# Another order of steps for two woven streams in an eight-core graph-attention kernel

### Which function is being tuned?

```python
h = jnp.maximum(_layernorm(x, axis=-1), 0.0)
x = x + _L0_gnn_ref(h, adj, Wq, Wk, Wv, Wo)      # 8 masked heads of width 32, relu, @ Wo
h = jnp.maximum(_layernorm(x, axis=-1), 0.0)
x = x + _L1_gnn_ref(h, adj, ...)                 # three layers, each:
#   scores = leaky_relu(si[:, None] + sj[None, :] + b, 0.2), masked softmax, agg = attn @ x
#   h = layernorm(x + agg) * g1 + beta1
#   x = layernorm(h + gelu(h @ W1 + b1) @ W2 + b2) * g2 + beta2      (W1 is 256 x 1024)
h = jnp.maximum(_layernorm(x, axis=-1), 0.0)
x = x + _L2_gnn_ref(h, adj, ...)                 # scores = (h W' A) (h W')^T, masked softmax, elu
h = jnp.maximum(_layernorm(x, axis=-1), 0.0)
x = x + _L3_gnn_ref(h, adj, ...)                 # rank-one scores as in L1, @ W, elu
```

### What was edited?

`ORDER` is replaced by another sequence of the same 378 digits (181 for each stream, 16 for the heads), for every engine alike. VectorE waits for the tiles of scores up to 48 (stream 0) or 64 (stream 1) ahead of the norm that writes `XN[s]`, which lies where the stacked queries of the last two groups were.

```diff
-ORDER = ("20222202222220202220000210000100111010110001100111011010110100100010000000000001",
-         "11001110010111100101011010010101010000000101100100010001011100010100010110011101",
-         "11111101000111011101100101011011001011001000000101101010010010000111010001011011",
-         "00111111111000110001110111101111101011111110011000010101010010010011010101011000",
-         "1111011101101011010110010110100010000100101100111011111111")
+ORDER = ("22200222202022022022200201000100011101000001110100111100011011000100011000000100",
+         "11000110110111100011101010010101000010000100110000000101000100101100001000010111",
+         "11011110111010010010110110000111111011100011000111011001000001000101011010110110",
+         "01011111011110110101111101111111101010111101100100010010011010010011010101000110",
+         "1110111110101011011100100101100010000100011110010111111111")
...
                     dve.wait_ge(x1_ready[s], 2)
                     statistics(s, 1, X[s])
                     yield
+                    dve.wait_ge(sT_ps, LAST_TILE if s else LAST_TILE - TILES)
                     norm(s, 1, X[s], XN[s])
```

### What did one profiled run look like?

How to read it: one execution, slowest core, us unless ns; L and a number is a source line. 1 busy time by engine, 2 the same in 40 slices (tenths; PEclk the granted TensorE clock), 3 DMA queues, 4 the chain that set the end, 5 groups by cost and what they waited for, 6 DMA issues and landing times.

```text
span 507.4 us, 7979 instructions; the slowest of 8 cores (494.6 to 507.4 us)
## 1 busy us (share of the span) xinstructions
PE 413.4 (81%) x2830; PEld 252.3 (50%) x2830; DVE 382.2 (75%) x982; ACT 265.3 (52%) x470; POOL 192.6 (38%) x169
## 2 busy tenths in 40 slices
PE   7677897488884768977988888898898989878775
PEld 6224332133333655644755665574575644556464
DVE  3869569986779988289389289469659368689877
ACT  2345475273655354537736925934944554444672
POOL 3323117711403335575455544646647510001110
PEclk9779899598997589999999999999999999999889
DMA  7768989740102000000000000000000000000002
GB/s 216 239 154 242 191 164 237 138 145 1 32 1 63 0 3 0 1 0 1 1 1 2 0 1 2 1 1 1 1 2 0 1 1 0 2 0 1 3 0 84
DMA packets 22263, 24.52 MB, mean 48 GB/s; under 512 B 6224, under 2 KB 17744, under 8 KB 21968
## 3 DMA queue, kind: packets, MB, share of 16 engines
q1 hardware_dynamic: 17744, 20.60, 13.9%
q0 software_dynamic: 4480, 3.41, 5.1%
HBM read 24.27 MB, written 3.15 MB: 54 GB/s over the span
## 4 chain that ended last, share of the span: by engine, by line
DVE 36%; PE 35%; ACT 13%; issue 10%; DMA 2%; POOL 1%; SPq 1%; ACTq 0%; DVEq 0%
PE Y L788 5%; ACT arena L1183 3%; PE U L380 3%; PE G L380 3%; PE G L382 3%; PE U L382 3%; PE U L381 3%; PE G L381 3%; PE U L767 2%; DVE arena L1486 2%; DMA x<-in_x 2%; ACT probs L1153 2%; DVE hT_lo L1278 2%; PE U L770 2%; ACT probs L1142 2%
## 5 line engine op out<-in xcount | busy, mean ns | idle before, releaser
L693 POOL TENSOR_TENSOR arena<-arena 128x512 f16<-128x512 f32 x48 | 60.0, 1253 | 61.6 <-ACT arena L1183 61.6
L1183 ACT ACTIVATE arena<-U,b_col 128x512 f32<-128x512 f32 x96 | 60.7, 685 | 42.7 <-PE Y L382 26.2
L380 PE MATMUL U<-hT_hi,weights_hi 128*128 128x512 f16 x128 | 50.3, 393 | 26.8 <-DVE hT_lo L1278 10.1
L368 POOL TENSOR_TENSOR rstd<-ve,minus_half 128x4 f32<-128x4 f32 x20 | 22.2, 1109 | 112.9 <-DVE mean_neg L498 112.9
L1094 ACT ACTIVATE arena<-U 128x512 f32<-128x512 f32 x64 | 35.6, 597 | 35.9 <-PE U L770 35.9
L1421 DVE TENSOR_TENSOR arena<-P,arena 128x512 f16<-128x512 f32 x40 | 27.4, 685 | 34.9 <-ACT arena L1163 34.8
L380 PE MATMUL Y<-weights_hi,arena 128*128 128x256 f16 x192 | 52.3, 272 | 1.4 <-POOL arena L693 0.7
L382 PE MATMUL Y<-weights_hi,arena 128*128 128x256 f16 x192 | 52.3, 273 | 0.0
L381 PE MATMUL Y<-weights_lo,arena 128*128 128x256 f16 x192 | 52.3, 272 | 0.0
L382 PE MATMUL U<-hT_hi,weights_lo 128*128 128x512 f16 x128 | 50.3, 393 | 0.0
L381 PE MATMUL U<-hT_lo,weights_hi 128*128 128x512 f16 x128 | 50.3, 393 | 0.0
(11 more groups left out here) (201 smaller groups left out, 1054.7 us busy)
## 6 DMA issues: line engine op xcount, KB each, us to landing
arena<-qk_parts SPq DMA_DIRECT2D x24, 128.0 KB, 2.9
weights_hi<-in_L_gnn_W POOLq DMA_DIRECT2D x6, 512.0 KB, 7.9
mask_self<-in_L_gnn_W SPq DMA_DIRECT2D x3, 1024.0 KB, 6.7
arena<-in_L_gnn_W SPq DMA_DIRECT2D x3, 1024.0 KB, 7.7
qk_parts<-arena SPq DMA_DIRECT2D x8, 256.0 KB, 6.2
x<-in_x SPq DMA_DIRECT2D x2, 512.0 KB, 7.3
z<-in_adj SPq DMA_DIRECT2D x1, 1024.0 KB, 10.0
probs<-in_adj SPq DMA_DIRECT2D x1, 1024.0 KB, 13.1
```

The source lines that it names most:

```text
L380: nc.tensor.matmul(dst, ah, bh, start=start, stop=False, skip_group_check=True)
L693: nc.gpsimd.tensor_tensor(GL[:, n % 2, :], GF[:, n % 2, :], GH[:, n % 2, :], ALU.subtract)\
L1183: nc.scalar.activation(dst[:, c % 2, :], U[c % 2][:, :], ACT.Gelu, bias=b1_col[:, l, c:c + 1]).then_inc(g_ready[s], 1)
```

### How fast was the old version?

| | before |
|---|---|
| time, median of 3 runs | 506.19 us |
| lowest and highest run | 504.25 and 506.93 us |
| span of the profiled execution (slowest core) | 507.4 us |
| spans of the eight cores in it | 494.6 to 507.4 us |
| TensorE matmul busy | 413.4 us (81%) |
| VectorE busy | 382.2 us (75%) |
| ScalarE busy | 265.3 us (52%) |
| GpSimd busy | 192.6 us (38%) |
| chain that ended last | VectorE 36%, TensorE 35%, ScalarE 13%, issue 10% |

### Did it help?

Change in run time: +1.4%.

The changed kernel takes 514.07 us, the median of 4 runs (513.29 to 525.35), beside 506.56 us for the kernel before (504.25 to 507.13, 4 runs). The ratio is 1.0145 with a 95% interval of 1.0101 to 1.0189. It is slower by some 7 us. (In the run of 525.35 us two cores of one die had a granted clock of 0.89 where the others had 0.93 to 0.95; the ratio leaves such runs out.)

A forecast was written before the change was run, and what follows sets the result against it. The critical path was taken to pass from TensorE to VectorE where the heads give way to the streams; 506.2 - 5 = 501.2 us, with nothing counted for later layers, 8 times in 10 between 495.5 and 506.5.

The forecast's parts named there:

- I count nothing for that.: Past the heads: stream 0's longer lead and other step neighbours may win or lose a microsecond or two per layer; counted as zero.
- A row that the prediction used: Dense stretch of a pair of layers, before the change: VectorE at 9.83 of 10 us beside TensorE at 8.04.
- The way to the other side: Second and third layers: VectorE's dense stretches coincide, TensorE waits 3 to 4 us more in each; 509 us; slower outcome 0.13.
- The gain at the heads: Heads' end: 5.7 us of stream 0's VectorE work moves ahead into partly idle time; 5 us counted as won.
- The four maxima: Stream 0's score maxima on VectorE, 2.5 us, taken before the last head reciprocals instead of behind them.
- the two small operations: VectorE operations behind stream 0's score maxima, 1.2 and 2.0 us, counted within the 5.7 us moved ahead.
- The new wait: VectorE's wait for scores that TensorE has passed by then; should cost nothing.
- the two norm steps side by side: At the heads: the new order puts stream 0's first two norm steps together; no cost counted.

### Why was the prediction wrong?

The prediction was 501.2 us, faster by 5 us, and the kernel takes 514.07 us for 506.56, slower by 1.45%.

**The main cause.** The new order lets stream 0 run through its second layer's up and down projections (the dense TensorE part of a layer) before stream 1 needs cover. Counted in the two orders: between the first step of stream 1's attention tail in the second layer and its turn, the order before gives 7 of the 20 steps of stream 0 that carry projection matmuls, the new one none. They have all been taken, and stream 0 is by then in its own score part, which is VectorE work like the tail of stream 1. With only this long reordering of the second and third layers put in, the kernel took 517.27 us; with everything but it, 507.34 us. Its second-layer part alone took 514.79 us. From a core's first output addition to its end (medians of the eight cores) the long reordering costs 9.0 us, 390.7 for 381.8, and its second-layer part 7.4 us of them. That the loss is made in this stretch is shown by these runs; that it hangs on these 7 steps is read from the orders and the traces, and no run gave stream 1 its cover back within the new order.

**How it costs time.** For some 30 us TensorE has only what two VectorE-heavy parts hand it. Measured on one core over the same 30 us of both kernels, TensorE's busy time fell from 26.07 to 18.74 us, with one wait of 6.6 us for VectorE's norm where the longest before was 1.4 us. Later TensorE has stream 1's projections and stream 0's aggregation in one row: it is full for 20 us with VectorE at 4.80 us of them. An engine that was idle does not get the time back. With the long reordering alone stream 0 came to the norm that ends its second layer 12.9 us earlier and to that of its third 8.5 us later, which shows that the lead bought nothing.

**VectorE also waits for GpSimd there.** In the starved stretch the new order puts GpSimd's work for stream 0's scores beside stream 1's turn. VectorE's two subtractions in that turn took 2.75 and 2.61 us (medians of the cores), for 1.94 and 0.68 before, and the turn on VectorE 6.9 us for 3.4. TensorE's next projection matmul follows the second of them within 0.2 us. All kernels here with the new second layer show this, and none with the old one does. How much of the 7.4 us it is was not measured by a run of its own: on one core, TensorE stood idle for it for 1.0 us and did filler work before that.

**"I count nothing for that."** This is the step that failed. The prediction saw that stream 0 gets more lead behind the heads, and that both orders meet again after 320 steps, and took the difference between for neutral, "a microsecond or two for each layer", counted as nothing. Meeting again at equal counts says nothing of what stood beside what. Put in alone, the reordering of the second and third layers cost 9.0 us. A row that the prediction used was a warning: with VectorE at 9.83 us beside TensorE at 8.04 in one window, both engines were nearly full together, and another order could lose that. The way to the other side that the prediction named was this mechanism, at 509 us and spread over two layers; measured, some 7.4 of the 9.0 us come from the second layer.

**The gain at the heads, sized at 5 of 5.7 us.** The direction was right: with only the steps woven into the heads moved, the kernel took 505.43 us (ratio 0.994), and from a core's first output addition to its end, the mark that leaves the noisy start out, 380.0 us for 381.8. The size was wrong for two reasons. First, the output addition of stream 1 now waits for its matmuls, 3.0 us in all, where before VectorE came late enough never to wait. The groups of VectorE in the changed kernel, 142 to 168 us (busy us, mean ns, idle before and what ended it):

```profile
L1335 DVE RECIPROCAL g_bc<-g_bc 128x128 f32<-128x128 f32 x4 | 3.4, 910 | 3.2 <-ACT g_bc L1121 3.2
L1392 DVE CUSTOM_DVE_ANT_0 z<-P,mask_self 128x512 f32<-128x512 f32 x4 | 2.5, 688 | 0.2 <-PE P L859 0.2
...
L1355 DVE TENSOR_TENSOR x<-x,G 128x512 f32<-128x512 f32 x2 | 1.4, 686 | 3.0 <-PE G L382 3.0
```

The four maxima (line 1392) take the same 2.5 us but stand ahead of the reciprocals now, and the additions (line 1355) wait for TensorE. And the heads' last low part (line 1344) starts 1.2 us later behind the first output addition (29.7 us for 28.5): ScalarE now has stream 0's moved operations directly ahead of the copy that this part waits for. Second, part of the 5.7 us was no work. Of the 1.2 and 2.0 us of the two small operations all but some 0.3 us are waits for GpSimd. The timeline of VectorE before (start, us, engine, line):

```profile
157.78 1.20 DVE L1401 SCALAR_TENSOR_TENSOR small<-small 128x4 f32<-128x4 f32 x1
159.00 2.04 DVE L1403 SCALAR_TENSOR_TENSOR eb<-small 128x4 f32<-128x4 f32 x1
```

and of GpSimd before:

```profile
156.45 2.50 POOL L710 TENSOR_TENSOR z<-z,probs 128x512 f32<-128x512 f32 x2 [20.50 <-ACT probs L1142]
158.91 2.12 POOL L702 TENSOR_TENSOR arena<-arena 128x1024 f16<-128x1024 f32 x1
```

Line 1401 ends when GpSimd's pair of additions ends, at 158.95 us, and line 1403 when its next operation ends, at 161.03. After, the same two lines run while GpSimd is idle:

```profile
145.44 0.16 DVE L1401 SCALAR_TENSOR_TENSOR small<-small 128x4 f32<-128x4 f32 x1
145.63 0.17 DVE L1403 SCALAR_TENSOR_TENSOR eb<-small 128x4 f32<-128x4 f32 x1
```

They take 0.16 and 0.17 us. So about 2.9 of the 5.7 us were waiting and not work. Its removal was a gain too, but the limit had by then become TensorE's output matmuls.

**The new wait** costs nothing that the trace shows: the norm behind it is released by GpSimd's power operation (1.2 us of idle time, on the core of the page), not by scores. This step came out as predicted. Putting the two norm steps side by side did have a price that I had not counted: GpSimd takes its norm after two more heads steps, and on the two cores that come there first (first output addition at 111.5 and 112.7 us) it stands behind weight splits that wait for a transfer; VectorE waits 5.3 and 5.4 us for it there. From the first output addition to the end these two take longest of the eight (395.1 and 393.3 us), but as they started it first they are not the slowest cores (506.6 and 506.0 us).

**The granted clock** was no term of the prediction. It dips in the starved stretch: 0.55 over 10 us on one core with the long reordering alone, 1.00 in the same 10 us before. The Trainium skill, page TensorE: Matmul & The Clock Gate, section "What's actually happening", says that an idle engine is held at 1.2 GHz and a busy one runs at 2.4 GHz; this trace agrees: TensorE was idle from 296.0 to 302.6 us, the granted clock was 0.50 (the lower level) from 298.1 to 308.3 us, and it was 1.00 in the full stretches after it. The dip is a consequence of the order, and on that core it lay where the kernel did not wait for TensorE: from 296.8 to 311.5 us the chain that ended last ran over VectorE and ScalarE alone. Filling the idle time with 14 more matmuls that feed nothing raised the clock of that window to 1.00 on four of the eight cores, and from the first output addition to the end the cores took 392.6 us, for 390.7 without them: TensorE's wait for the norm fell from 6.6 to 3.5 us, and its wait for the two slow subtractions rose from 1.0 to 3.6 us (one core). In the changed kernel itself, from 130 us after the first output addition to the end, TensorE is idle for 44.3 us instead of 37.6 and busy for 214.3 instead of 214.1 (medians of the cores): the loss of 6.9 us there shows as idle time. With the long reordering alone both grow, idle to 42.5 and busy to 218.0 us.

**What stays open.** How the 7.4 us that the second-layer part costs divide into the missing cover, VectorE's waits for GpSimd in the turn and the lower clock was not separated by runs: the dip moved instead of going away. With everything but the long reordering, 1.2 us of the heads' small gain are missing at the end (381.2 for 380.0 us). Stream 1 loses its lead over before between the end of its third layer and the norm behind it; why was not looked into.

### What carries over to other kernels?

When two streams share the engines, list for each stretch that is heavy on one engine how many steps of the other engine's work the other stream still has there: a stream that runs ahead uses up the cover of the one behind it, and here neither its early milestones nor equal counts later on made that good. Look at GpSimd as well: a step that only moves can land beside a VectorE operation that then waits for it. Measure such changes from a mark behind the noisy start of each core; here the eight cores of one execution agreed within 3.3 us from it on, while their whole times differed by 12.8 us.

### What did the runs show of the hardware?

An operation on 128 x 4 numbers took 2.04 us of VectorE instead of 0.16 us, while GpSimd ran a subtraction over SBUF; its end and GpSimd's end agree to 0.01 us in the timeline above (159.00 + 2.04 = 161.04, and 158.91 + 2.12 = 161.03). The Trainium skill, page SBUF — State Buffer, section "SBUF: two separate sides", says that the two engines share one pair of ports and that the pair is an exclusive lock: "There are deep queues that would have to be drained to share, so HW doesn't try." It names VectorE operations with two SBUF inputs against a GpSimd operation that reads SBUF, and lines 1401 and 1403 are of this kind; the trace agrees.

It is not only tiny operations: two subtractions of 128 x 512 numbers took 2.75 and 2.61 us on VectorE beside GpSimd operations, where the second takes 0.68 us with GpSimd done.

In the kernel before, a core's first 114 to 126 us, with the loads and most of the heads, vary by 11.6 us between the cores of one execution, and the 380 us behind them by 3.3 us.
